# Window attention by pairs of units, with one VectorE reduction for the maxima of both score banks

**Profiler page.** How to read it: one execution, slowest core, us unless ns; L and a number is a source line. 1 busy time by engine, 2 the same in 40 slices (tenths; PEclk the granted TensorE clock), 3 DMA queues, 4 the chain that set the end, 5 groups by cost and what they waited for, 6 DMA issues and landing times. The chain is left out here.

```text
span 13311.9 us, 232541 instructions
## 1 busy us (share of the span) xinstructions
PE 13073.4 (98%) x75912; PEld 11002.0 (83%) x75912; DVE 11188.8 (84%) x14394; ACT 8262.6 (62%) x10982; POOL 4846.0 (36%) x4383
## 2 busy tenths in 40 slices
PE   8999899999998999999999999899999999999999
PEld 7999877777776777777777777699999999999999
DVE  7777577777776888888888888699999999999999
ACT  6888644444445777777777777555555555555555
POOL 1000122222223666666666666433233333323332
PEclk9999999999999999999999999899999999999999
DMA  7999888888885555555555555445445444544443
GB/s 220 282 282 280 260 284 281 283 284 287 278 282 176 137 141 144 144 142 134 138 136 140 144 144 142 131 111 130 128 112 130 129 114 127 130 128 113 130 129 88
DMA packets 1791298, 2327.47 MB, mean 175 GB/s; under 512 B 44032, under 2 KB 1546880, under 8 KB 1741056
## 3 DMA queue, kind: packets, MB, share of 16 engines
q1 hardware_dynamic: 1704960, 1839.90, 45.2%
q0 software_dynamic: 86016, 484.84, 16.4%
HBM read 1507.15 MB, written 817.40 MB: 175 GB/s over the span
## 5 line engine op out<-in xcount | busy, mean ns | idle before, releaser
L77 PE MATMUL e_ps<-e_xh,e_th 128*128 128x480 f32 (+7 forms) x8640 | 2946.3, 341 | 19.3 <-DVE e_xl L1563 19.3
L79 PE MATMUL e_ps<-e_xh,e_tl 128*128 128x480 f32 (+7 forms) x8640 | 2954.9, 342 | 0.0
L78 PE MATMUL e_ps<-e_xl,e_th 128*128 128x480 f32 (+7 forms) x8640 | 2948.0, 341 | 0.0
L1156 DVE TENSOR_REDUCE c_nmax<-c_ps_s 128x2 f32<-128x512 f32 x2048 | 1405.2, 686 | 760.5 <-PE c_ps_s L1011 708.8
L1116 ACT ACTIVATE c_prob<-c_ps_s,c_nmax 128x256 f32<-128x256 f32 x4096 | 1714.2, 471 | 411.5 <-DVE c_nmax L1156 377.4
L1504 POOL TENSOR_TENSOR e_g<-e_t 128x3777 f32<-128x3777 f32 x192 | 1246.0, 6490 | 1460.8 <-DVE e_xl L1563 1404.2
L77 PEld LDWEIGHTS e_ps<-e_xh,e_th 128*128 128x128 f32 x8640 | 1621.5, 188 | 104.0 <-DVE e_xl L1563 19.9
L78 PEld LDWEIGHTS e_ps<-e_xl,e_th 128*128 128x128 f32 x8640 | 1623.7, 188 | 86.6
L79 PEld LDWEIGHTS e_ps<-e_xh,e_tl 128*128 128x128 f32 x8640 | 1622.1, 188 | 80.6
L1534 ACT ACTIVATE e_th<-e_g 128x1920 fp32r<-128x1920 f32 x384 | 1582.4, 4121 | 3.0
L1569 DVE TENSOR_TENSOR e_tl<-e_g,e_th 128x1920 fp32r<-128x1920 f32 x384 | 1524.1, 3969 | 7.6 <-ACT e_th L1534 3.8
(11 more groups left out here) (156 smaller groups left out, 27564.1 us busy)
## 6 DMA issues: line engine op xcount, KB each, us to landing
e_t<-kpad POOLq DMA_DIRECT2D x384, 944.8 KB, 10.5
b_t<-in_w POOLq DMA_DIRECT2D x1152, 96.0 KB, 6.0
q<-a_tok SPq DMA_DIRECT2D x32, 3072.0 KB, 17.6
k<-a_tok SPq DMA_DIRECT2D x64, 1536.0 KB, 9.9
v<-a_tok SPq DMA_DIRECT2D x32, 3072.0 KB, 18.2
b_raw_v<-v SPq DMA_DIRECT2D x24, 4096.0 KB, 30.1
b_raw_q<-q SPq DMA_DIRECT2D x24, 4096.0 KB, 18.3
b_raw_k<-k SPq DMA_DIRECT2D x24, 4096.0 KB, 32.2
```

The source lines that it names most:

```text
L77: pe.matmul(out, w_hi, x_hi, start=start, stop=False)
L78: pe.matmul(out, w_hi, x_lo, start=False, stop=False)
L79: return pe.matmul(out, w_lo, x_hi, start=False, stop=stop)
L1156: dve.tensor_reduce(nmax[:, h, :], ps_s[:, h % 2, :].rearrange("p (b t) -> p b t", b=2), AX.X, ALU.max, negate=True).then_inc(maxed, 1)
```

**Old kernel.**

| what | value |
|---|---|
| time, median of 3 runs | 13321.97 us (13319.42 to 13325.76) |
| the profiled execution's own time, and its span | 13313.61 us, 13311.9 us |
| busy over the span: PE, PEld, DVE, ACT, POOL | 98%, 83%, 84%, 62%, 36% |
| granted TensorE clock, mean | 0.994 of full speed |
| mean of one maximum of a unit, 128 x 512 (L1156), 2048 times | 686 ns |
| mean of one exponential, 128 x 256 (L1116), 4096 times | 471 ns |
| attention at 6500 to 6900 us: PE, DVE, ACT busy | 396.76, 327.14, 303.19 us of 400 |
| one window, matmul starts on PE: a score to its first turn of probabilities | 0.78 to 0.82 us |
| the same: four turns of probabilities, eight weighings, eight turns of q and k | 0.43 to 0.53, 1.01, 0.79 us |

**Task.**

```python
def _L0_conv_ref(x, w_qk, b_qk, w_q5, b_q5, w_k5, b_k5, w_v, b_v, w_cape, b_cape):
    ...
    q = im2cswin(conv2d(q, w_q5, b_q5, pad=2, groups=DIM) + cape)
    k = im2cswin(conv2d(k, w_k5, b_k5, pad=2, groups=DIM) + cape)
    vw = im2cswin(v)
    q = q * SCALE
    attn = jnp.einsum('whqd,whkd->whqk', q, k)
    attn = jax.nn.softmax(attn, axis=-1)
    out = jnp.einsum('whqk,whkd->whqd', attn, vw)
    ...
    return windows2img(out, H_SP, W_SP, H, W) + cape
...
x = x + _L0_conv_ref(_gn(x), ...)
x = x + _L1_conv_ref(_gn(x), ...)
return x
```

**Change tried.** TensorE goes through a window in two halves. A half scores two units into both banks, turns back the output of the pair before the last, weighs the last pair, and turns the probabilities of two units; the first half ends with the turn of q and k of the window two ahead. VectorE has one reduction for both banks (128 x 1024 into 128 x 4) in place of two (128 x 512 into 128 x 2), which waits for both scores; ScalarE's exponentials of either unit wait for it. ScalarE's and VectorE's orders are written out anew, the two operations that split k lie on either side of a reduction, and the pieces of the statistics are cut into two in the first half and the rest in the second. The mathematical operations are otherwise the same.

```diff
--- before.py
+++ after.py
@@ -1048,23 +1048,24 @@
                 m.then_inc(backed, 1)
 
             def window(n, p, first, ahead):
-                for u in range(4):
-                    if u < 2:
-                        score(n, u + 2, p)
-                    elif ahead >= 1:
-                        score(n + 1, u - 2, 1 - p)
-                    turn_probs(n, u)
-                    if u == 0 and not first:
+
+
+                for two in range(2):
+                    for u in range(2):
+                        if two == 0:
+                            score(n, u + 2, p)
+                        elif ahead >= 1:
+                            score(n + 1, u, 1 - p)
+                    if not first:
+                        turn_back(n - 1, two)
+                    if two == 1:
+                        weigh(n, 0, p)
+                    elif not first:
                         weigh(n - 1, 1, 1 - p)
-                    if u == 1:
-                        if not first:
-                            turn_back(n - 1, 1)
-                        if ahead >= 2:
-                            turn(n + 2, p)
-                    if u == 2:
-                        weigh(n, 0, p)
-                    if u == 3:
-                        turn_back(n, 0)
+                    for u in range(2):
+                        turn_probs(n, 2 * two + u)
+                    if two == 0 and ahead >= 2:
+                        turn(n + 2, p)
 
             pe.wait_ge(id_landed, 16)
             pe.sem_inc(probs_turned, 4)
@@ -1081,6 +1082,7 @@
                 window(n + 1, 1, False, 2)
             window(WINDOWS - 2, 0, False, 1)
             window(WINDOWS - 1, 1, False, 0)
+            turn_back(WINDOWS - 1, 0)
             weigh(WINDOWS - 1, 1, 1)
             turn_back(WINDOWS - 1, 1)
 
@@ -1110,28 +1112,29 @@
                 act.activation(outT[:, :], ps_w[:, 0:TOKENS], ACT.Copy).then_inc(out_sb, 1)
 
             def exps(n, h):
-                act.wait_ge(maxed, n * 4 + (h + 1))
+                act.wait_ge(maxed, n * 2 + (h // 2 + 1))
                 act.wait_ge(probs_turned, n * 4 + (h + 1))
                 for b in range(2):
                     act.activation(prob[:, h, b, :], ps_s[:, h % 2, b * TOKENS:(b + 1) * TOKENS], ACT.Exp,
                                    bias=nmax[:, h, b:b + 1]).then_inc(expd, 1)
 
             def window(n, p, ahead, first=False):
-                for h in range(HEADS):
-                    if h == 1 and not first:
-                        take_out(n * 2 - 1)
-                    if h == 3:
-                        take_out(n * 2)
-                    if h == 2 and ahead >= 2:
-                        upper_q(n + 2, p)
-                    if h % 2:
-                        take_probs(n, h)
-                    if h < 2:
-                        exps(n, h + 2)
-                    elif ahead >= 1:
-                        exps(n + 1, h - 2)
-                    if h >= 2 and ahead >= 2:
-                        upper_k(n + 2, p, h - 2)
+                exps(n, 2)
+                if not first:
+                    take_out(n * 2 - 1)
+                exps(n, 3)
+                take_probs(n, 1)
+                if ahead >= 2:
+                    upper_q(n + 2, p)
+                    upper_k(n + 2, p, 0)
+                if ahead >= 1:
+                    exps(n + 1, 0)
+                take_out(n * 2)
+                if ahead >= 1:
+                    exps(n + 1, 1)
+                take_probs(n, 3)
+                if ahead >= 2:
+                    upper_k(n + 2, p, 1)
 
             for n in range(2):
                 upper_q(n, n)
@@ -1151,9 +1154,11 @@
 
         @block.vector
         def _(dve):
-            def rowmax(n, h):
-                dve.wait_ge(scores, n * 4 + (h + 1))
-                dve.tensor_reduce(nmax[:, h, :], ps_s[:, h % 2, :].rearrange("p (b t) -> p b t", b=2), AX.X,
+            def rowmaxes(n, two):
+
+                dve.wait_ge(scores, n * 4 + (2 * two + 2))
+                dve.tensor_reduce(nmax[:, 2 * two:2 * two + 2, :].rearrange("p h b -> p (h b)"),
+                                  ps_s[:, :, :].rearrange("p h (b t) -> p (h b) t", b=2), AX.X,
                                   ALU.max, negate=True).then_inc(maxed, 1)
 
             def lower_q(n, p):
@@ -1184,39 +1189,39 @@
                                   view(flat, 0, [[HP, 2 * HEADS], [1, HD]]),
                                   view(rden[p][:, :], 0, [[1, 2 * HEADS], [0, HD]]), ALU.mult).then_inc(scaled, 1)
 
-            def statistics(i, h, k):
-
-                if k == 0:
+            def statistics(i, h, k, some=(0, 6)):
+
+                if k == 0 and some[0] == 0:
                     dve.wait_ge(x1_made, i * 16 + ((h + 1) * HW + 2))
                     dve.wait_ge(st_stored[h], i * 16 + 16)
-                for g in range(k * NORM_GROUPS // PARTS, (k + 1) * NORM_GROUPS // PARTS):
+                for g in list(range(k * NORM_GROUPS // PARTS, (k + 1) * NORM_GROUPS // PARTS))[some[0]:some[1]]:
                     m = dve.bn_stats(st[h][:, g * 6:g * 6 + 6], x1t[h][:, g * PER_NORM * WH:(g + 1) * PER_NORM * WH])
-                if k == PARTS - 1:
+                if k == PARTS - 1 and some[1] == 6:
                     m.then_inc(bn_done, 1)
 
             def image(i, first, last):
                 for w in range(2 * HW):
                     n, p = i * 16 + w, w % 2
                     end = last and w + 1 == 2 * HW
-                    for h in range(HEADS):
-                        if h < 2:
-                            rowmax(n, h + 2)
-                        elif not end:
-                            rowmax(n + 1, h - 2)
-                        if h % 2 == 0:
-                            take_probs(n, h)
-                        if h == 0 and not end:
-                            for e in range(2):
-                                lower_k(n + 1, 1 - p, e)
-                        if h == 2 and not (first and w == 0):
-                            scale(n - 1, 1 - p)
-                        if h == 2 and not (last and w + 2 >= 2 * HW):
-                            lower_q(n + 2, p)
-
-                        if h == 3 and w >= HW + 2:
-                            statistics(i, 0, w - HW - 2)
-                        elif h == 3 and 2 <= w < HW and not first:
-                            statistics(i - 1, 1, w - 2)
+
+                    part = (i, 0, w - HW - 2) if w >= HW + 2 else (i - 1, 1, w - 2) if 2 <= w < HW and not first else None
+                    if not end:
+                        lower_k(n + 1, 1 - p, 0)
+                    rowmaxes(n, 1)
+                    if not end:
+                        lower_k(n + 1, 1 - p, 1)
+                    take_probs(n, 0)
+                    if part:
+                        statistics(*part, (0, 2))
+                    if not end:
+                        rowmaxes(n + 1, 0)
+                    if not (first and w == 0):
+                        scale(n - 1, 1 - p)
+                    take_probs(n, 2)
+                    if not (last and w + 2 >= 2 * HW):
+                        lower_q(n + 2, p)
+                    if part:
+                        statistics(*part, (2, 6))
 
             dve.sem_inc(probs_sb[0], 1)
             dve.sem_inc(probs_sb[1], 1)
@@ -1225,8 +1230,7 @@
             for e in range(2):
                 lower_k(0, 0, e)
             lower_q(1, 1)
-            rowmax(0, 0)
-            rowmax(0, 1)
+            rowmaxes(0, 0)
             image(0, True, False)
             with dve.Fori(1, IMAGES - 1) as i:
                 image(i, False, False)
```

**Estimate beforehand.** TensorE bounds, busy 396.76 of 400 us; halves of 4.4 and 4.2 us sum to 8.5 to 8.6 us against 8.55, 0 to 75 us more over 512 windows: likeliest 13355 us, range 13230 to 13500, chance of slower 0.44.

**Effect.** Change in run time: +1.2%.

The changed kernel takes 13487.11 us (13483.38 to 13487.71, 4 runs) beside 13320.69 us for the kernel before (13318.31 to 13325.76): ratio 1.0124, 95% interval 1.0111 to 1.0136. It is slower by 166 us. Nearly all of that lies in the attention: by the trace, from the start of the first score to the start of the last it takes 4544.6 us (4167.5 to 8712.1) against 4382.2 us before (4161.8 to 8544.0), 162 us more.

The account below looks back on a forecast made before the run.

Parts of the forecast that it names:

- The chain of the second bank: Attention window: from the second score's follow-up through reduction, exponentials and take-out 3.4 us, plus score 0.8: 4.2 us a half.
- The estimate of the reduction: VectorE's merged maximum over both score banks: 1.22 us for 1024 elements, at about 1.0 ns an element more.
- First step that was off: TensorE's work in the half with the turn of q and k: 4.4 us, above the 4.2 us chain.
- Second step that was off: Window sum of 8.5 to 8.6 us set against today's 8.55 us: 0 to 0.15 us more a window.
- VectorE's lateness: VectorE's half with four pieces of statistics fills about 4.6 us, delaying the next maxima some 0.2 us, mostly absorbed.
- The other side: TensorE's grouped scores and transposes save changes of kind, statistics waits go: 0.2 us less a window, 13220 us; faster 0.31.
- the rival that grouping costs the time: Experiments' rival: grouping TensorE's work into pairs costs time by itself; about 13480 us with reductions apart; no chance given.

**Why the prediction was right, and where its size was short.**

The main cause of the 166 us is the merged reduction for the first two units of a window. The two score banks form a ring: a bank may be written again when its own exponentials are done, and these now wait for one reduction of 1.22 us over both banks. In the half of a window in which TensorE has no turn of q and k, that chain is longer than TensorE's own work, and TensorE waits. A window of the attention outside an image's edge takes 8.78 us against 8.47 us before; 512 times 0.31 us is 159 us.

That reduction is not the whole account, as four kernels show that differ only in it and in where VectorE makes the statistics:

| median time, us | reduction merged | reduction apart |
|---|---|---|
| statistics as in the changed kernel | 13487 | 13405 |
| statistics in the half with the turn, but for an image's last window | 13464 | 13232 |

With the merge in place, moving the statistics is worth 23 us at most (9 us by the ratios to the kernel before, 1.0124 and 1.0117), so the merge sets the pace of the changed kernel. Taking the merge out gains 82 us of the 166 as long as the statistics stay, and 232 us once they are moved. Under the merge's wait lies a second one: TensorE's turn of q and k waits for VectorE, whose new order has statistics ahead of what the turn needs. With that wait alone the kernel is still 95 us slower than the one before (13405 against 13310 us). With both gone the kernel is 77 us faster than the one before (13232 against 13310 us).

**The chain of the second bank, right in mechanism and size.** The prediction had this chain, from both scores over one long reduction, two pairs of exponentials and a take-out to the next score, at 4.2 us a half, longer than TensorE's 3.6 us of work in the half without the turn of q and k. The trace shows a half of 4.23 us, and 3.65 us with the reduction taken apart. Two runs bear out where: with the reduction split only ahead of that half, windows without statistics fell from 8.76 to 8.24 us; with it split only ahead of the other half the kernel took 13493 us, no less. A third bears out the chain itself: with the take-out behind the exponentials, off the chain, such windows fell by 0.28 us.

**The estimate of the reduction, right.** From 0.69 us for 512 elements and 0.56 us for 384 the prediction made 1.22 us for 1024; the profile has 1222 ns. The merge saves VectorE 2 x 686 - 1222 = 150 ns a pair, where it was busy 82% of the stretch before. The Trainium skill, "Perfetto Trace Analysis", section "Optimizing Scalar/DVE Operations", puts the fixed part of a VectorE operation that reads PSUM at about 125 ns beside these 150, and says that larger operations can help if the engine is saturated; if it isn't but makes others wait, "breaking up instructions may allow work to be completed sooner". For the first two units the trace agrees: splitting theirs gained 82 us. For the other two it does not: splitting only theirs gained nothing (13493 us), and splitting both pairs took 40 us more than splitting the first alone (13446 against 13405 us).

**First step that was off: the half with the turn, short by 0.13 us.** The prediction put TensorE's work there at 4.4 us; it is 4.53 us. It had the turn back at 0.2 us, but from its start to the weighing's is 0.31 us; the eight turns of probabilities in a half take 0.93 us, not 0.9. Over 512 windows 0.13 us is 67 us, the largest term that was missing.

**Second step that was off: the comparison.** The prediction's sum of the two halves, 8.5 to 8.6 us, holds no image's edge, and it was set against 8.55 us, a mean over 400 us that holds edges. An edge adds 1.4 us to one window of 16, 0.09 us a window; the right figure was 8.47 us, another 41 us. With that and with 4.53 us, 8.76 - 8.47 = 0.29 us a window or about 150 us would have come out, in place of 0 to 75 us. So the direction was right, with a stated chance of 0.44, and for the reason given, but the forecast size was less than half of the measured one: at most 75 us by the sum, 166 us measured. That the time lay inside the range is owed to a range whose end, 13500 us, stood some 100 us above what the sum gave.

**VectorE's lateness, hidden rather than small.** The prediction had VectorE some 0.2 us late in windows with statistics and called that mostly absorbed. In the changed kernel windows with statistics and without are indeed alike, 8.8 us, but only because the chain of the score banks waited longer. With the reduction of the first two units taken apart it came out: TensorE's turn of q and k waited 135 us in 3000 us for VectorE's last split of k, against 29 us in the changed kernel, windows with statistics took about 0.5 us more than those without (8.7 to 8.9 against 8.24 us), and the kernel stopped at 13405 us.

**The other side, real and masked.** The strongest way to faster was put at 13220 us, 0.2 us less a window: grouped scores and transposes lose changes of kind, and the waits of windows with statistics go. With the reduction of the first two units apart and the statistics moved (all windows but the last of an image) each window takes 8.24 us, 0.23 less than before, and the kernel 13232 us. From start to start (medians) the four scores of a window went from 3.19 to 2.94 us and its sixteen turns of probabilities from 1.92 to 1.80 us, while the turns back and the turn of q and k took some 0.15 us more. So the gain lies where operations are grouped, and the rival that grouping costs the time is out. The waits of windows with statistics had little to give: before, these windows took 8.49 us against 8.42 us without.

**What stays open.** Why VectorE stops 7 us at its loop's edge when the last statistics come half a window earlier. The stop followed that one placement in both directions, 15.5 us against 10.3 us for the window, and the image's loads were under way during the long stops. The trace ties the end of the stop to a transfer of the instruction queue: VectorE went on 1.9 to 2.2 us after one had started, at the long stops and at the short ones, and at the long ones it started 4.5 to 6.4 us after the stop began. That it is VectorE's instructions that come, and that they come late because of the loads, is inferred; no run took the loads away.

**What to carry to other kernels.**

One operation for two buffers of a ring saves its fixed cost, here 0.15 us, and puts both buffers' consumers behind the slower end of both; with the two buffers of this kernel that was paid where TensorE had less work than the chain between two writes of one buffer, here 0.5 us a window for 0.15 us of VectorE's time, and not in the other half. Lay out a window half by half, with each half's work beside its chain, and compare with a steady window, not with a mean that holds the edges. When a wait is taken away and little comes of it, look for the one that stood under it, and test the suspect in a pair that differs in nothing else.

**What the runs showed that was not expected.**

- Moving a few VectorE operations by half a window, all of them still ahead of the same loop edge, made that edge 7.0 us long instead of 1.3 us, and with it the kernel 191 us slower (13423 against 13232 us). At the long stops the image's loads were under way and the transfer of the instruction queue started late.
- A stop of VectorE cost TensorE clock as well. While TensorE stood still for 6.96 us the granted clock fell to 1.2 GHz, where it stayed for 6.8 us, and the turn of q and k behind the wait took 1.62 us instead of 0.85 us. The mean granted clock of the kernel was 0.985 against 0.992 with the short stops.
- The handover from VectorE's long reduction to ScalarE took 0.12 us (6502.57 to 6502.69) where the prediction had taken 0.04 us.
- The profile's idle time of TensorE hardly shows the wait for the score banks: the 0.50 us in a half is spread over gaps that the modelled ends of matmuls cover, and the stretch still reads 98% busy. Start to start shows it at once.
